# GpSimd's program without loops, its transfers reading their indices in place

## The diff under test

Every hardware loop of GpSimd is replaced by code written out for all 28 chunks. Each transfer takes its index column straight from `dst_i`, `src_i`, `row_i` or `out_i`; the tiles `ix` and `ix2`, the copies into them, the waits for those copies and the waits for landed chunks ahead of the copies go, and so do the 28 spare columns of the index tiles with the VectorE memsets that filled them. The waits for free buffers stay.

```diff
-TX = T + 2 * C
...
-        src_i, dst_i = sb("src_i", [P, TX], I32), sb("dst_i", [P, TX], I32)
+        src_i, dst_i = sb("src_i", [P, T], I32), sb("dst_i", [P, T], I32)
...
-        out_i, row_i = (sb(n, [P, TX], I32) for n in ("out_i", "row_i"))
+        out_i, row_i = (sb(n, [P, T], I32) for n in ("out_i", "row_i"))
...
-        ix, ix2 = sb("ix", [P, R4, C], I32), sb("ix2", [P, R4, C], I32)
-        PAIR = 2 * C
...
-            staged = [0]
-
-            def pair_of(tile, b):
-                return tile[:, b:b + 2, :].rearrange("p b t -> p (b t)")
-
-            def stage(k, b, source):
-                nc.gpsimd.tensor_copy(pair_of(ix, b), source[:, bass.ds(k * C, PAIR)]).then_inc(S["idx_staged"], 1)
-
-            def chunks(source, ready, fire, landed, landed0=0, peel=1, prior=None):
-
-
-
-
-                def four(j):
-                    for b in range(R4):
-                        k = j * R4 + b
-                        ready(k, b, j)
-                        if b % 2 == 0:
-                            pool.wait_ge(S["idx_staged"], j * 2 + (staged[0] + b // 2 + 1))
-                        take_turn()
-                        fire(k, b, j)
-                        if b % 2 == 0:
-                            n = j + (1 if b == 2 else 0)
-                            if not (isinstance(n, int) and n == 0):
-                                pool.wait_ge(landed[(b + 2) % R4], n * (16 * C) + landed0)
-                                pool.wait_ge(landed[(b + 3) % R4], n * (16 * C) + landed0)
-                            elif prior:
-                                pool.wait_ge(prior[2], NB4 * 16 * C)
-                                pool.wait_ge(prior[3], NB4 * 16 * C)
-                            take_turn()
-                            stage(k + 2, (b + 2) % R4, source)
-
-                if staged[0]:
-                    pool.wait_ge(S["idx_staged"], staged[0])
-                    if prior:
-                        pool.wait_ge(prior[0], NB4 * 16 * C)
-                        pool.wait_ge(prior[1], NB4 * 16 * C)
+            def gather(table, buf, index, k, landed):
+                for t in range(C):
+                    at = k * C + t
+                    nc.gpsimd.indirect_dma_start(out=buf[:, k % R4, t, :], out_offset=None, in_=table,
+                                                 in_offset=bass.IndirectOffsetOnAxis(ap=index[:, at:at + 1], axis=0)).then_inc(landed[k % R4], 16)
+
+
+            for k in range(CH):
+                if k >= R4:
+                    pool.wait_ge(xg_st[k % R4], (k // R4) * 16)
                     take_turn()
-                stage(0, 0, source)
-                turns(pool, NB4, four, peel=peel)
-                staged[0] += CH // 2 + 1
-
-            def gather(table, buf, b, landed):
-                for t in range(C):
-                    nc.gpsimd.indirect_dma_start(out=buf[:, b, t, :], out_offset=None, in_=table,
-                                                 in_offset=bass.IndirectOffsetOnAxis(ap=ix[:, b, t:t + 1], axis=0)).then_inc(landed, 16)
-
-
-            def xd_ready(k, b, j):
-                if not (isinstance(j, int) and j == 0):
-                    pool.wait_ge(xg_st[b], j * 16)
-
-            chunks(dst_i, xd_ready, lambda k, b, j: gather(x, GX, b, xg_ld[b]), xg_ld)
+                gather(x, GX, dst_i, k, xg_ld)
             pool.wait_ge(S["a_tr"], BLOCKS)
-
-            def gat_ready(k, b, j):
-                if not (isinstance(j, int) and j == 0):
+            take_turn()
+            for k in range(CH):
+                if k >= R4:
                     pool.wait_ge(S["g_xc"], k - R4 + 1)
                     take_turn()
-
-            chunks(src_i, gat_ready, lambda k, b, j: gather(x, G, b, g_ld[b]), g_ld, prior=xg_ld)
+                gather(x, G, src_i, k, g_ld)
...
-            def scatter_chunk(k, b, j):
-
-                if b % 2 == 0:
-                    pool.wait_ge(S["out_idx_staged"], j * 2 + (b // 2 + 1))
-                    take_turn()
+            def scatter_chunk(k):
                 pool.wait_ge(S["f_o"], k + 1)
                 take_turn()
                 for t in range(C):
-                    nc.gpsimd.indirect_dma_start(out=out, out_offset=bass.IndirectOffsetOnAxis(ap=ix2[:, b, t:t + 1], axis=0),
-                                                 in_=OB[:, b, t, :], in_offset=None,
-                                                 bounds_check=N - 1, oob_is_err=False).then_inc(o_st[b], 16)
-                if b % 2 == 0:
-                    n = j + (1 if b == 2 else 0)
-                    if not (isinstance(n, int) and n == 0):
-                        pool.wait_ge(o_st[(b + 2) % R4], n * (16 * C))
-                        pool.wait_ge(o_st[(b + 3) % R4], n * (16 * C))
-                    take_turn()
-                    stage_out(k + 2, (b + 2) % R4)
-
-            def stage_out(k, b):
-                nc.gpsimd.tensor_copy(pair_of(ix2, b), out_i[:, bass.ds(k * C, PAIR)]).then_inc(S["out_idx_staged"], 1)
+                    at = k * C + t
+                    nc.gpsimd.indirect_dma_start(out=out, out_offset=bass.IndirectOffsetOnAxis(ap=out_i[:, at:at + 1], axis=0),
+                                                 in_=OB[:, k % R4, t, :], in_offset=None,
+                                                 bounds_check=N - 1, oob_is_err=False).then_inc(o_st[k % R4], 16)
             pool.wait_ge(S["rows_ready"], 1)
             def carried_row(l):
...
                 for b in range(RING):
                     pool.wait_ge(x1_st[b], (l + 1) * RINGS)
-                def ready(k, b, j):
-                    if not (isinstance(j, int) and j == 0):
+                for k in range(CH):
+                    if k >= R4:
                         pool.wait_ge(S["l_gfree"], k + (CH * l - R4 + 1))
-
-                chunks(row_i, ready, lambda k, b, j: gather(tab_dram[l], GX, b, l_ld[b]), l_ld,
-                       landed0=(l + 1) * NB4 * 16 * C)
+                        take_turn()
+                    gather(tab_dram[l], GX, row_i, k, l_ld)
                 if l < 2:
                     carried_row(l)
                     for b in range(2):
...
                                                  in_=yrow[:, :], in_offset=None).then_inc(S["s_stored"], 16)
                     pool.wait_ge(S["s_stored"], 48 + 16 * l)
-            stage_out(0, 0)
             for b in range(RING):
                 pool.wait_ge(x1_st[b], 4 * RINGS)
-
-            def scatter_four(j):
-                for b in range(R4):
-                    k = j * R4 + b
-                    scatter_chunk(k, b, j)
-                    if isinstance(k, int) and k == 0:
-                        carried_row(2)
-
-            turns(pool, NB4, scatter_four)
+            for k in range(CH):
+                scatter_chunk(k)
+                if k == 0:
+                    carried_row(2)
...
-            for tile in (dst_i, out_i, row_i):
-                v.memset(tile[:, T:TX], 0)
```

More of the change, by code:

```diff
@@ L264, in build @@
             c_tr c_ev c_m3 c_h3 c_o c_u c_sq c_var c_sd c_O
-            idx_staged out_idx_staged turn
+            turn
             g_xc g_trx g_trd g_tre g_ev g_lg g_z g_de g_ex g_ab g_hsfree g_S
```

## What the kernel has to compute

```python
hn = (inputs_node @ W_node).reshape(n, H, D)
logits = leaky_relu(w_k[src] + w_q[dst] + w_e)
...
attn = ex / denom[dst]
out = segment_sum(hn[src] * attn[:, :, None], dst) + bias + inputs_node
...
# three times, with self loops of weight 1 added; deg = segment_sum(ew, col)
xw = x @ W
norm = dis[row] * ew * dis[col]
out = segment_sum(xw[row] * norm[:, None], col) + b
...
x = _layernorm(x + attention(x)); x = _layernorm(x + gcn(x))
```

## Where the time went without the edit

| | |
|---|---|
| Median of three executions | 3197.39 us |
| Profiled execution, its own time | 3193.54 us |
| Its span | 3191.8 us |
| GpSimd (POOL) busy | 2379.9 us (75%), 2458 instructions |
| VectorE (DVE) busy | 1948.2 us (61%) |
| TensorE (PE) busy | 1689.9 us (53%) |
| ScalarE (ACT) busy | 1180.3 us (37%) |
| Row transfers by GpSimd, layers / `src` / scatter / `dst` | 1183.6 / 396.6 / 385.8 / 380.3 us busy |
| Idle ahead of them | 354.1 / 117.9 / 118.5 / 118.1 us |
| Chain of waits, by engine | POOL 43%, issue 15%, DMA 6%, DVE 2% |
| Instruction-loading queues | 43 + 84 packets, 0.70 + 0.69 MB |
| Scatter transfer, issue to landing | 2.2 us median |

### One profiled run, no edit

How to read it: one execution, slowest core, us unless ns; L and a number is a source line. 1 busy time by engine, 2 the same in 40 slices (tenths; PEclk the granted TensorE clock), 3 DMA queues, 4 the chain that set the end, 5 groups by cost and what they waited for, 6 DMA issues and landing times.

```text
span 3191.8 us, 42482 instructions
## 1 busy us (share of the span) xinstructions
PE 1689.9 (53%) x10241; PEld 1442.9 (45%) x10241; DVE 1948.2 (61%) x3695; ACT 1180.3 (37%) x2741; POOL 2379.9 (75%) x2458
## 2 busy tenths in 40 slices
PE   3666665766666466666566566657676662000000
PEld 2555564656656455555355555535555542000000
DVE  6877785888888654545345444436887776633430
ACT  2666665455445433333232333315555441100000
POOL 6777777777777377777757777757777777777777
PEclk9999997555555677777677777758988885555555
DMA  4777674444444466566465565538787764221210
GB/s 140 227 219 215 206 227 130 148 153 143 157 153 133 172 210 200 192 207 201 141 215 194 196 214 194 190 110 274 261 268 257 251 206 159 93 74 66 78 55 19
DMA packets 291965, 554.23 MB, mean 174 GB/s; under 512 B 65759, under 2 KB 74205, under 8 KB 291838
## 3 DMA queue, kind: packets, MB, share of 16 engines
q1 hardware_dynamic: 216254, 478.05, 43.0%
q0 software_dynamic: 75584, 74.78, 10.8%
HBM read 309.38 MB, written 245.87 MB: 174 GB/s over the span
## 4 chain that ended last, share of the span: by engine, by line
POOL 43%; issue 15%; DMA 6%; DVE 2%; PE 1%; POOLq 1%; ACT 0%; SPq 0%; DVEq 0%; ACTq 0%
POOL GX L633 32%; POOL out_rows L677 10%; DMA GX<-tab_dram,ix 6%; POOL ix L595 0%; POOL G L633 0%; POOLq L677 0%; PE ps L901 0%; DVE B L1609 0%; PE ps L896 0%; DVE SS L1611 0%; DMA tab_dram<-yrow,seam_i 0%; PE ps L891 0%; DVE PR L1619 0%; DMA G<-in_x,ix 0%; DVE SS L1481 0%
## 5 line engine op out<-in xcount | busy, mean ns | idle before, releaser
L633 POOL DMA_INDIRECT GX<-tab_dram,ix x1176 | 1183.6, 1006 | 354.1 <-issue 340.0
L633 POOL DMA_INDIRECT G<-in_x,ix x392 | 396.6, 1012 | 117.9 <-issue 116.8
L677 POOL DMA_INDIRECT out_rows<-G,ix x392 | 385.8, 984 | 118.5 <-issue 117.9
L633 POOL DMA_INDIRECT GX<-in_x,ix x392 | 380.3, 970 | 118.1 <-issue 115.7
L755 PE MATMUL ps<-ident,G 128*128 128x128 f32 x1564 | 266.0, 298 | 49.1 <-DMA G<-tab_dram 30.6
L1607 DVE COPY B<-SS 128x64 f32<-128x64 f32 x84 | 19.9, 237 | 414.2 <-DMA GX<-tab_dram,ix 414.1
L1133 ACT ACTIVATE rows_sb<-DH 128x512 f32<-128x512 f32 x196 | 122.1, 623 | 343.9 <-DVE DH L1565 343.9
L755 PEld LDWEIGHTS ps<-ident,G 128*128 128x128 f32 x1564 | 200.6, 154 | 57.0 <-issue 51.9
L1565 DVE TENSOR_TENSOR DH<-ps,b_bc 128x512 f32<-128x512 f32 x196 | 130.3, 686 | 150.8 <-PE ps L934 150.8
L1029 ACT ACTIVATE junk_a<-ps,slotf 128x196 bf16<-128x196 f32 x392 | 161.1, 423 | 138.0 <-DVE isend L1405 138.0
L934 PE MATMUL ps<-W1b,TS 128*128 128x128 f32 (+1 forms) x782 | 132.1, 324 | 151.0 <-DVE DH L1565 151.0
(11 more groups left out here) (291 smaller groups left out, 4759.4 us busy)
## 6 DMA issues: line engine op xcount, KB each, us to landing
tab_dram<-rows_sb SPq DMA_DIRECT2D x291, 256.0 KB, 4.2
G<-tab_dram SPq DMA_DIRECT2D x291, 256.0 KB
tab_dram<-Y SPq DMA_DIRECT2D x84, 448.0 KB, 2.6
IN<-tab_dram SPq DMA_DIRECT2D x84, 448.0 KB
pre_dram<-PR SPq DMA_DIRECT2D x84, 448.0 KB, 5.7
IN<-srcT_dram SPq DMA_DIRECT2D x98, 256.0 KB
G<-in_x SPq DMA_DIRECT2D x97, 256.0 KB
rows_sb<-tab_dram SPq DMA_DIRECT2D x97, 256.0 KB
```

The costliest lines, as they stand in the source:

```text
L633: nc.gpsimd.indirect_dma_start(out=buf[:, b, t, :], out_offset=None, in_=table, in_offset=bass.IndirectOffsetOnAxis(ap=ix[:, b, t:t + 1], ...
L677: nc.gpsimd.indirect_dma_start(out=out, out_offset=bass.IndirectOffsetOnAxis(ap=ix2[:, b, t:t + 1], axis=0), in_=OB[:, b, t, :], in_offset ...
```

## Expected

GpSimd's stream was taken to bound the kernel; 7.5 us for copies, 2.6 for long src_i copies and 3.4 plus 0.8 for starts made about 14 us, less one or two, giving 3184 us (3173 to 3196, 8 times in 10).

## Timing with the edit

The kernel now needs 0.83% less time.

The kernel went from 3197.14 us (median of four, 3195.07 to 3203.76) to 3173.24 us (median of four, 3167.79 to 3175.44). The ratio is 0.9917 with a 95% interval of 0.9903 to 0.9931, so the kernel is 22 to 31 us faster by the timed executions (the two medians lie 23.9 us apart). The two profiled spans differ by less, 3191.8 - 3172.3 = 19.5 us; what follows accounts for those 19.5 us.

What follows compares the result with a forecast made beforehand.

Steps and rivals of the forecast that it cites:

- GpSimd sets the pace: Five long stretches and the scatter, 2352 row transfers: time taken from GpSimd's stream shortens the end almost one for one.
- the loops' branches and the loading of straight-line code matter little: GpSimd's written-out code should keep the loop's pace: straight-line first four chunks already show the loop's 0.30 us gap.
- The rival of 3325 us from code loading: Code loading grows by half from 127 packets, each holding GpSimd about 2.2 us; slower by over 0.3% had chance 0.12.
- the waits for landed chunks ahead of a copy cost nothing: Removing them gains nothing: the chunk was issued a whole chunk earlier, and no gap beside a copy exceeds the ordinary.
- a copy costs 0.10 us net: Two gathers with a copy between take 2.60 us, without about 2 x 1.25; over 75 copies 7.5 us.
- 2.6 us added for the long copies from `src_i`: The loop's 12 copies from src_i last 445 ns against 0.23 us elsewhere, adding 12 x 0.22 = 2.6 us.
- there are 75 copies: Count of staging copies removed from GpSimd's stream, used to price them at 7.5 us.
- The 4.2 us for the starts of the stretches: First gathers of five stretches wait for their copy: 3.4 us in four waits, about 0.8 us in the fifth.

## Looking back

### Why the prediction was right in its direction and too small

The main cause of the measured gain: in the stretch that gathers rows by `src`, eleven of the fifteen index copies delayed the next row transfer by about 0.34 us, and that put its start into a VectorE instruction with two SBUF inputs, the one that adds the bias (UU<-IN,bias_bc), which held it until its end: 1.80 us for a transfer that otherwise takes 0.94. Without the copies the profiled span fell by 19.5 us, and that stretch alone by 15.2 us (519.5 to 504.3). With the copies put back in that stretch alone it took 518.3 us and the kernel 3186.7 instead of 3173.2; with the same copies four transfers later 506.5 and 3174.2; with the copies in their old place but the VectorE instruction's bias read from PSUM 505.5 and 3177.9, and there the nine transfers behind a copy that met this instruction took 0.97 or 0.98 us. (In that last run the holds by another VectorE instruction, UU<-UU,rows_sb, also fell by 5.8 us, by luck; so the fall of the stretch from 518.3 to 505.5 us is more than the moved operand gave.) With nothing removed from the kernel before, and only the copies of this stretch moved by four transfers, the stretch took 505.9 us and the kernel 3181.0, 8 to 17 us less than unmoved.

- That GpSimd sets the pace, so that what leaves its stream shortens the end nearly one for one: right. The six stretches and what lies around them add up to the span, and the 15.2 us of one stretch arrived at the end.
- That the loops' branches and the loading of straight-line code matter little: right. The kernel before with its loops written out and the copies kept took 3197.25 us, 1.0007 of before (0.9995 to 1.0018). The rival of 3325 us from code loading did not appear; the loading packets rose from 127 to 143, and the longest issue gap ahead of a GX gather stayed 0.3 us. The Trainium skill (Runtime: NRT & Kernel Launch, Instruction fetch mechanics) says that a taken branch out of the loaded window stalls; no such stall shows in these loops.
- That the waits for landed chunks ahead of a copy cost nothing: right. In the kernel before, the twelve copies of this stretch's loop stood idle for 0.0 us ahead of them. With the waits kept and the copies moved by four transfers, the stretch took 506.5 us.
- That a copy costs 0.10 us net, read from one copy in the first layer, times 75 = 7.5 us, with 2.6 us added for the long copies from `src_i`: the step that failed. It priced the copy alone and put the transfer behind it at its ordinary length. For the `src` stretch these terms come to 15 x 0.10 + 2.6 = 4.1 us, and the stretch fell by 15.2; the 11.1 us between them are the fall in the excess of long transfers (25.9 to 14.8 us), 9.4 of it held by the one VectorE instruction. In the timeline a copy and the transfer behind it, from the start of the transfer ahead, cost 3.78 - 2.59 = 1.19 us: 0.34 us of delay and 0.85 us of waiting for VectorE. The forecast did see that the loop's copies from `src_i` last 445 ns, priced that at 0.22 us each and did not ask what held them. It was the same thing that then held the transfer: VectorE. With the copies moved, they took 216 ns.
- That there are 75 copies: miscounted. It left out the 15 of the scatter, so 90 went. At 0.10 us each that is 1.5 us more; the scatter's stretch fell by 1.5 us (507.4 to 505.9).
- The 4.2 us for the starts of the stretches: too large. All that lies before, between and behind the stretches fell by 2.2 us; at the start of the `src` stretch 1.1 us of waiting for TensorE and 0.8 for the copy became one wait of 3.0 us for TensorE.
- In the layers the removed copies brought nothing: the three stretches together took 1544.6 us before and 1546.3 after. About 0.10 us for each of 45 copies went, 4.5 us, but the excess of long transfers rose from 72.2 to 78.9 us. There one transfer in nearly every chunk meets VectorE's PR<-SS,IN, both inputs in SBUF, and is held for up to 1.4 us, depending on where in it the transfer starts. The first layer's stretch took 510.8 to 512.0 us in the three kernels that kept the copies there, and 511.6 to 514.7 in the four without. That the holds there are long or short by where the starts happen to fall is read from the timeline; no run isolated it.

So the forecast's terms add up to 14 us, of which it took 13, against 19.5 us in the spans and 22 to 31 by the timed executions. It came as near as it did in part by luck: 11.1 us of held transfers were missing in one stretch, while the layers brought nothing of the 4.5 us forecast for them and the starts at most half of their 4.2. Why the timed executions differ by more than the two spans stays open: the profiled execution of before, 3193.5 us, lies under the four timed ones' median of 3197.1, and executions of that one kernel ran from 3188.8 to 3204.5 us. Over 21 further executions its median was 3195.8 us, 22.6 above the kernel after.

### What to carry to other kernels

A small instruction on the engine that sets the pace costs what it moves, not what it lasts. Before pricing it from one example, look at the instruction behind it in every stretch: the same copy cost 0.10 us in one and 1.19 us in another. An unusually long copy on GpSimd (445 against 226 ns) was here a sign that VectorE held it, and then the transfers beside it are worth reading one by one. Where such a collision repeats in each turn, moving the copy by a few transfers, or reading one VectorE operand from PSUM, got the time back here with no work removed. A saving forecast for one stretch can be lost again in another, as in the layers here, when every later start shifts against the other engine's work.

### What the runs showed of the hardware

A row transfer of GpSimd by indices (indirect DMA) that starts while VectorE runs an elementwise instruction with both tensor inputs in SBUF, and not in its first 0.04 us or so, is held until that instruction ends; it then ends 0.76 to 0.85 us behind it, where a free one takes 0.94 us in all. The start decides, and the edge is sharp: in the kernels before and after, transfers that started in the first 0.03 us of UU<-UU,rows_sb, PR<-SS,IN or rows_sb<-rows_sb,dst took 0.94 to 0.96 us, and all that started 0.05 us or more into them, with over 0.25 us of them left, were held. If the VectorE instruction starts behind the transfer, as by 0.22 us in the `src` stretch after, the transfer takes 0.94 or 0.95 us as a rule; one in the kernel before that started 0.23 us ahead of such an instruction took 1.60 us, and no run explains it. With the bias in PSUM instead, nothing was held by that instruction (0.97 or 0.98 us). Two SBUF inputs are not the only case: in the `dst` stretch of the kernel before, 22 of 61 transfers that start in HB<-IN,heads_c, a TENSOR_SCALAR with one tensor input, took over 1.1 us, at most 1.23. Timeline of the kernel after; first a transfer of the `src` stretch at the edge, then both cases in one chunk of the first layer:
```profile
593.61 1.15 DVE L1428 TENSOR_TENSOR UU<-UU,rows_sb 128x896 f32<-128x896 f32 x1
593.64 0.94 POOL L589 DMA_INDIRECT G<-in_x,src_i  x1 [0.30 <-issue]
...
1110.44 2.16 DVE L1544 TENSOR_TENSOR_SCAN SS<-ps,B 128x960 f32<-128x960 f32 x1
1111.53 0.94 POOL L589 DMA_INDIRECT GX<-tab_dram,row_i  x1 [0.31 <-issue]
...
1112.63 1.75 DVE L1552 TENSOR_TENSOR PR<-SS,IN 128x896 f32<-128x896 f32 x1
1112.77 2.38 POOL L589 DMA_INDIRECT GX<-tab_dram,row_i  x1 [0.30 <-issue]
```
The transfer at 593.64 starts 0.03 us into its instruction and takes 0.94 us. The transfer at 1111.53 starts in the middle of a 2.16 us scan with an input in PSUM and takes 0.94 us. The one at 1112.77 starts 0.14 us into PR<-SS,IN, both inputs in SBUF, and ends at 1115.15, 0.77 us behind its end at 1114.38. The Trainium skill (SBUF — State Buffer, Who interferes with whom) states that a VectorE instruction with two SBUF inputs contends with a GpSimd instruction that reads SBUF, through a read interface that they share. The runs here agree, for the copies (0.44 to 0.50 us against 0.22) and for the row transfers (1.80 against 0.94), whose indices lie in SBUF; that it is the reading of the indices that waits is inferred, and no run isolated it.

In the kernel after, holds of this kind and the few other long transfers still add up to about 100 us of GpSimd's stream (the excess column summed).
